# Attention block: residual input rows loaded and x1 tiles stored through ScalarE's DMA queue instead of SyncE's

## The diff under test

The 64 loads of x rows and the 64 stores of x1 tiles leave SyncE's stream for ScalarE's, with the same waits. The loads of tiles 0 to 3 stand between the four y products of a batch's first half, each behind the wait for its product. From row tile 4 on a load, and from row tile 3 on the store of the tile three before, stand at the end of a row tile's ScalarE work. The store of tile 5 stands ahead of the splits of the next batch's x, and those of tiles 6 and 7 behind them. In the last batch SyncE keeps the stores of tiles 6 and 7.

```diff
+        def load_rows(eng, b, i):
+            eng.wait_ge(x1_stored[i % 4], (b * 2 + i // 4) * 16 + FREE)
+            eng.dma_start(rows[:, i % 4, :], x_tiles[b * NT + i]).then_inc(rows_loaded[i % 4], 16)
+        def store(eng, b, i):
+            eng.wait_ge(x1_ready, b * NT + i + 1)
+            eng.dma_start(x1_view[b, i], rows[:, i % 4, :]).then_inc(x1_stored[i % 4], 16)
...
         @block.sync
...
-                load_rows(b, 0)
                 store_v(b, 2)
                 shifts(b, 2)
-                for i in range(1, 4):
-                    load_rows(b, i)
...
-                    if it >= 4:
-                        load_rows(b, it)
...
-                    if it >= 3:
-                        store(b, it - 3)
...
-                store(b, NT - 3)
                 if last:
                     wait_full(sp, b, ("av", NT - 1))
                     load_w2(range(NWQ // 2, NWQ))
-                store(b, NT - 2)
-                store(b, NT - 1)
+                    store(sp, b, NT - 2)
+                    store(sp, b, NT - 1)
...
         @block.scalar
...
                             wait_full(act, b, name)
+                            if it == 0:
+                                load_rows(act, b, e)
...
                     if it in C_AT:
                         c_high(b, it)
+                    if it >= 4:
+                        load_rows(act, b, it)
+                    if it >= 3:
+                        store(act, b, it - 3)
                 probs_hi(b, NT - 1)
                 scale_diag(b, NT - 1)
+                store(act, b, NT - 3)
...
                 else:
                     for c in range(NXC):
                         split_x(b + 1, c)
+                    store(act, b, NT - 2)
+                    store(act, b, NT - 1)
```

More of the change, by code:

```diff
@@ L441, in load_w2 @@
                     sp.dma_start(w2_raw[:, f, :], w2_view[:, f, :]).then_inc(w2_loaded[q], 16)
[L443 to L450, removed]
             def stream(r):
```

## What the kernel has to compute

```python
# B, S, D = 8, 1024, 512; FF = 2048; all float32
q, k, v = split(x @ W_qkv + b_qkv)
A = softmax(causal(q k^T / sqrt(D)))
C = w0 * v_prev + w1 * v + w2 * v_next        # v shifted by one row each way
attn = A @ C - diag(A)[:, :, None] * (w2 * v_next)
x1 = layernorm(x + attn)
h = gelu(x1 @ ternary(W1).T + b1)             # ternary: round and clip to -1, 0, 1 by the mean of |W|
out = layernorm(x1 + h @ ternary(W2).T + b2)
```

## The kernel as it stood

| | before |
|---|---|
| median of 3 runs | 1752.61 us (1750.46 to 1752.78) |
| profiled execution | 1751.62 us, span 1749.8 us |
| TensorE (PE) busy | 1732.3 us, 99% |
| VectorE (DVE) busy | 1255.2 us, 72% |
| ScalarE (ACT) busy | 511.5 us, 29% |
| GpSimd (POOL) busy | 582.7 us, 33% |
| SyncE waits for x1 to be normalized, ahead of its stores | 237.7 us, 56 times |
| SyncE waits for x1 to be stored, ahead of its row loads | 58.1 us, 24 times |

### One profiled run, no edit

The page is one execution under the profiler, slowest core; times in us unless marked ns, Lnnn a source line. Parts: engine busy times, 40 slices in busy tenths (PEclk is TensorE's granted clock), DMA queues, the critical chain, the costliest instruction groups (busy, mean ns, idle before and its releaser), DMA issues.

```text
span 1749.8 us, 23506 instructions
## 1 busy us (share of the span) xinstructions
PE 1732.3 (99%) x8008; PEld 1446.8 (83%) x8008; DVE 1255.2 (72%) x2409; ACT 511.5 (29%) x871; POOL 582.7 (33%) x593
## 2 busy tenths in 40 slices
PE   9999999999999999999999999999999999999998
PEld 7888888888888888878888888888888888888887
DVE  6777868676777868668976677677767776777673
ACT  4333323233333334254322222222222212221221
POOL 3645555563646455452220112011201121112110
PEclk9999999999999999999999999999999999999999
DMA  7524252443524252577012021202120212021201
GB/s 249 175 85 150 83 189 93 145 137 113 163 93 158 84 175 90 182 244 265 24 49 72 26 71 49 72 24 72 48 72 24 72 48 72 24 72 48 72 0 49
DMA packets 97474, 172.00 MB, mean 98 GB/s; under 512 B 7074, under 2 KB 23714, under 8 KB 96932
## 3 DMA queue, kind: packets, MB, share of 16 engines
q1 hardware_dynamic: 96868, 170.56, 28.9%
q10 hardware_dynamic: 576, 1.05, 0.2%
HBM read 121.25 MB, written 50.34 MB: 98 GB/s over the span
## 4 chain that ended last, share of the span: by engine, by line
PE 91%; DMA 4%; DVE 2%; SPq 1%; issue 1%; ACT 0%; POOL 0%; POOLq 0%; DVEq 0%
PE psum L496 37%; PE psum L1084 26%; PE psum L1098 26%; DMA v_rows<-v 2%; PE psum L531 2%; DMA stage<-w2T_in 1%; DMA bq_row<-bq_in 1%; PE psum L538 0%; DMA v_next<-v_rows 0%; DVE hid_lo L1229 0%; SPq L479 0%; DVE w_below L260 0%; SPq L372 0%; ACT stage L708 0%; DVE w2t L262 0%
## 5 line engine op out<-in xcount | busy, mean ns | idle before, releaser
L1098 PE MATMUL psum<-w2t,hid_hi 128*128 128x512 f32 x1024 | 398.5, 389 | 0.9 <-DVE hid_lo L1229 0.9
L1084 PE MATMUL psum<-x1T_hi,weights 128*128 128x512 f32 x1024 | 399.0, 390 | 0.0
L1084 PE MATMUL psum<-x1T_lo,weights 128*128 128x512 f32 x1024 | 398.5, 389 | 0.0
L1098 PE MATMUL psum<-w2t,hid_lo 128*128 128x512 f32 x1024 | 398.4, 389 | 0.0
L1136 ACT ACTIVATE hid<-psum,b_col 128x512 f32<-128x512 f32 x256 | 176.6, 690 | 707.2 <-PE psum L1084 707.2
L1227 DVE CAST hid_hi<-hid 128x512 fp32r<-128x512 f32 x240 | 116.6, 486 | 238.5 <-ACT hid L1136 237.6
L1098 PEld LDWEIGHTS psum<-w2t,hid_hi 128*128 128x128 f32 x1024 | 192.4, 188 | 41.4 <-issue 1.5
L1084 PEld LDWEIGHTS psum<-x1T_hi,weights 128*128 128x128 f32 x1024 | 192.1, 188 | 40.6 <-DVE weights L262 0.7
L1084 PEld LDWEIGHTS psum<-x1T_lo,weights 128*128 128x128 f32 x1024 | 192.3, 188 | 39.8
L1098 PEld LDWEIGHTS psum<-w2t,hid_lo 128*128 128x128 f32 x1024 | 192.3, 188 | 39.6
L1171 POOL TENSOR_TENSOR var_eps<-mean_var,pool_const 128x1 f32<-128x1 f32 x64 | 21.8, 340 | 561.9 <-DVE mean_var L1243 561.9
(11 more groups left out here) (111 smaller groups left out, 2750.5 us busy)
## 6 DMA issues: line engine op xcount, KB each, us to landing
stage<-xT_in SPq DMA_DIRECT2D x32, 512.0 KB, 5.2
v_rows<-v SPq DMA_DIRECT2D x64, 256.0 KB, 2.7
v_prev<-v_rows SPq DMA_DIRECT2D x64, 256.0 KB, 2.7
v_next<-v_rows SPq DMA_DIRECT2D x64, 256.0 KB, 3.0
rows<-x_in SPq DMA_DIRECT2D x64, 256.0 KB, 4.1
x_scratch<-rows SPq DMA_DIRECT2D x64, 256.0 KB, 2.0
stage<-x_scratch SPq DMA_DIRECT2D x16, 1024.0 KB, 5.4
out<-stage SPq DMA_DIRECT2D x15, 1024.0 KB, 4.2
```

The costliest lines, as they stand in the source:

```text
L1084: mm = pe.matmul(main_ps[f % 2], w1t[:, d, f * P:(f + 1) * P], part[:, u, d, :], start=(d == 0 and part is x1T_hi), stop=(d == KD - 1 and ...
L1098: mm = pe.matmul(out_ps[t], part[:, f % 4, t * P:(t + 1) * P], w2t[:, f, :], start=(f == 0 and part is hid_hi), stop=(f == KF - 1 and part ...
```

## Timing with the edit

Run time went up by 0.85%.

The changed kernel took 1766.34 us (median; 1762.37 to 1768.91) against 1751.73 us before in the same comparison: ratio 1.0085, 95% interval 1.007 to 1.010. A second comparison, later and with other runs of both, gave 1762.95 against 1752.16 us, 1.0077 (1.005 to 1.0103). The change made the kernel 0.8% slower, 11 to 15 us.

The account below looks back on a forecast made before the run. The prediction took TensorE to bound the attention. It added 4 us for tile 0's store and 1 us for tile 5's to 1752.6 us, giving 1757.6, and predicted 1757.5 us, between 1752 and 1763.

Parts of the forecast that it names:

- The sign: Whole kernel: slower, 1757.5 us; chances 0.58 slower, 0.32 within 0.2%, 0.10 faster.
- the kind of cause: ScalarE's stream: moved DMA starts, some behind waits for normalize, hold ScalarE and through it TensorE.
- both terms: Tile 0's store, 4 us over 8 batches, and tile 5's store at batch ends, 1 us in all.
- The step that TensorE is what bounds the time, and that freeing SyncE can save little: Attention: TensorE busy 1732.3 of 1749.8 us, so shortening SyncE's waits for x1 can hardly save time.
- The price of a start on ScalarE: ScalarE's queue: each DMA start occupies about 0.47 us, the 128 of them about 60 us.
- The term for tile 0's store: Row tile 3: store waits for normalize, delays yT_hi, yT_lo and a bank; TensorE loses about 0.5 us a batch.
- The term for tile 5's store: Batch end: store waits for normalize, holds next splits about 2 us; TensorE loses 0 to 0.4 us, 1 in all.
- The statement that most starts fall into idle time of ScalarE: From row tile 5 on ScalarE already waits for VectorE's work after normalizing, so stores wait for nothing new.
- The strongest way to no change: Tile 0's store: earlier v rows move GpSimd's work, normalize takes half its 1.11 us; about 1752 us; within 0.2%: 0.32.

## Afterwards

### Why the prediction was too low

The prediction was 1757.5 us, 5 us slower; measured were 11 and 15 us slower in two comparisons. The sign was right and so was the kind of cause; the sizes of both terms were not, and one term was missing.

**The main cause**: ScalarE executes in order, and behind a store's wait for VectorE's normalize and its DMA start stands work that TensorE needs within a microsecond. Two of the eight stores of a batch stand where there is no slack. The store of tile 0 stands ahead of the y high part and costs 0.81 us a batch, over the 8 batches 6.4 us in one trace and 5.6 in a second; with it alone moved behind the y products the kernel took 1759.7 us, and that place lost nothing. The store of tile 5 stands ahead of the splits of the next batch's x and costs 0.91 us at each of 7 batch borders, 6.3 us; with it alone moved behind the splits the kernel took 1757.5 us, and that place lost nothing. With both moved, and the first four loads at the end of their own row tiles, as many transfers on ScalarE's queue took 1746.8 us, 0.27% less than the kernel before (interval 0.14 to 0.39%). So neither the starts as such nor the second queue costs the time, but the places. In the two traces of the changed kernel the loop's losses had grown to 15.6 and 11.6 us when the last batch began; against the one trace of the kernel before, the last batch took back 4.9 and 4.6 us of that, and 10.7 and 7.0 us were left at the end.

**The step that TensorE is what bounds the time, and that freeing SyncE can save little** held for the body of the attention: with the places mended, the last batch began 0.25 us earlier than in the kernel before. That well-placed variant gained 5.4 us in the median all the same; in its trace the gain (7.8 us) lies in the last batch, where the kernel before has pauses of 1.35, 0.33, 2.21 and 1.68 us on TensorE. There SyncE also brings the MLP's weights, and these do not come early. Ahead of the pause of 2.21 us, ScalarE waits 4.20 us for them before it can write the y high part:

```profile
758.72 1.06 ACT L708 ACTIVATE stage<-stage 128x1024 f32<-128x1024 f32 x1 [4.20 <-DMA stage<-w1T_in]
759.77 0.67 ACT L651 ACTIVATE yT_hi<-psum,u_col 128x512 fp32r<-128x512 f32 x1
761.37 0.41 PE L496 MATMUL psum<-xT_hi,yT_hi 128*128 128x384 f32 x1 [2.21 <-DVE yT_lo L804]
```

ScalarE's waits for these weights sum to 13.7 us in the kernel before and to 4.8 us in the well-placed variant. But with only the store of tile 0 moved behind the y products, and SyncE freed as much, they sum to 11.8 us, with a pause of 3.73 us on TensorE. With all transfers on SyncE and only the waits added to ScalarE's stream they sum to 9.6 us, and the pauses of 1.35 and 2.21 us are gone. So what removes the pauses, the freed stream or another timing of the engines, stays open.

**The price of a start on ScalarE**, 0.47 us by the four starts at the launch, was near: 0.37 us for the start itself and 0.49 us until ScalarE's next instruction (264.48 to 264.97, and 313.39 to 313.88). There are 126 of them and not 128, as SyncE keeps two stores, which changes nothing in the argument.

**The term for tile 0's store, 0.5 us a batch, was mis-sized: 0.81.** The chain was the forecast one, and in the third batch the idle time was 0.48 us. But idle time of a pipelined engine is not its loss: the matmul before had started 0.87 us earlier instead of 0.23, and the one behind it came 0.34 us later instead of 0.23; 0.75 us is gone in these two distances alone. With the wait alone, without the start, this place costs 0.27 us: the two in series make the price.

**The term for tile 5's store, 0 to 0.4 us a border and 1 us in all, was the largest miss: 0.91 us a border, 6.3 us.** The prediction saw the splits 2 us late (2.3 measured), and stopped there with a guess. Followed on, the delay goes through VectorE's own order: it waits 1.73 us for the split, then come the low parts, the residual of two tiles, two normalizes, and only then the copy of the first v product, whose bank the third v product needs. The slack had to be counted at that last step, not at the first. With the wait alone, without the start, this place costs 0.38 us.

**The statement that most starts fall into idle time of ScalarE** missed the loads of tiles 0 to 3, which were no term of the sum. They stand between the wait for a y product and its high part, and delay it: in batches 1 to 6 the third high part ends 9.86 us or more after the first y product's start, and 9.31 us in the kernel before. The first y half, with the v product behind it, loses 0.52 and 0.32 us a batch in two traces, 4.6 and 1.4 us over the run. The delay uses up slack, and what more is lost hangs on VectorE's add for the shifted v rows, just ahead of the low part that frees the bank: where it took 1.57 us or more, beside GpSimd, 0.42 to 0.73 us went, where it took 0.69 us, 0.06 to 0.09. In the kernel before it took 1.57 us in two of these halves as well, and they were no longer than the others. With the transfers left to SyncE and only the waits added, the first half loses 0.08 us, with the loads at the end of their row tiles 0.07. Put ahead of the first product instead, the four loads made it worse, 1.36 us: they then hold up the loads of shifted v rows that GpSimd and VectorE need for the same bank.

**The strongest way to no change**, that GpSimd's work would move away from the normalize, did not happen: at tile 0's store normalize took 1.11 us after as before.

### What to carry to other kernels

Moving a DMA to a compute engine's queue moves its wait into that engine's program, so look at each place for the instruction behind it and for what that instruction releases, and follow the delay through every engine's order to the one that bounds the time. Here two of eight stores a batch cost 12 to 13 us over the run, and at the places of the other six the traces show no steady loss. Placing the same transfers behind the urgent work, instead of ahead of it, took these losses away and turned +0.8% into -0.3%. A start moved earlier is not free either: with four loads started just ahead of the other queue's, that queue's first load took 5.00 us to reach its reader instead of 2.72.

### What was not expected of the hardware

A pause of TensorE costs more than its idle time: 0.48 us idle went with a loss of 0.81 us, and 0.62 us with 0.91.

A pause of some 2 us can also be followed by a stretch at half the clock. In the kernel before, windows of the last batch (stretch, length, busy us of PE, PEld, DVE, ACT, POOL, then the granted clock, DMA share, GB/s), around the pause that ends at 761.37:

```profile
759.00:761.00 2.00, 0.16 (x2) 0.00 (x0) 0.52 (x1) 1.44 (x3) 0.00 (x0) 1.00 0.25 44
761.00:763.00 2.00, 1.63 (x7) 1.66 (x8) 1.97 (x4) 0.41 (x1) 0.00 (x0) 0.78 0.96 339
763.00:765.00 2.00, 2.00 (x9) 2.00 (x8) 1.89 (x7) 1.85 (x4) 0.36 (x1) 0.50 0.99 351
765.00:767.00 2.00, 2.00 (x15) 1.91 (x15) 0.28 (x3) 0.60 (x2) 2.00 (x2) 0.87 0.78 291
```

TensorE is granted 0.50, 1.2 instead of 2.4 GHz, behind a pause of 2.21 us. With only the store of tile 0 moved, a pause of 3.73 us ends at 769.88 us; the granted clock was 0.56 in the 2 us in which it ends (768 to 770) and 0.50 in the 4 us behind. The changed kernel's pause of 2.06 us in batch 0 was followed by none, nor was one of 3.51 us in the kernel with the waits alone. What decides it, these runs do not show. The mean granted clock of the changed kernel's first four executions was 0.999 in the profiled one (1762.4 us) and 0.997 or 0.998 in the other three (1766.1 to 1768.9 us), which have no trace; so part of the 11 to 15 us may be clock rather than waits, and how much stays open.

VectorE's adds can take longer beside GpSimd's work: the same c_sum add in the third batch took 0.69 us in the kernel before (first line) and 1.57 us in the changed one, where GpSimd was multiplying v_next at the time:

```profile
231.73 0.69 DVE L853 TENSOR_TENSOR c_sum<-c_sum,v_prev 128x512 f32<-128x512 f32 x1
...
236.48 1.64 POOL L747 TENSOR_TENSOR v_next<-v_next,tap_row 128x512 f32<-128x512 f32 x1
237.10 1.57 DVE L854 TENSOR_TENSOR c_sum<-c_sum,v_prev 128x512 f32<-128x512 f32 x1
```

GpSimd's multiply began first and ended at 238.12, VectorE's add 0.55 us later. The Trainium skill, "SBUF — State Buffer", section "SBUF: two separate sides", says that the two engines share a pair of ports, which one instruction holds to its end; the 1.57 against 0.69 us agree with that.
